# A fourth convolution product split into rounded and remainder parts, in a slot-scheduled sequence of attention and convolution

### Which function is being tuned?

```python
for idx in range(L):                                   # L = 8
    x = relu(conv3x3(x, conv_w[idx]) + conv_b[idx])    # 128 -> 128 channels, SAME
    seq = x.mean((-2, -1))
    ht, ct = dsu(seq, ht, ct)                          # small cell; hx, cx below are image 0's
    if idx != 0:
        k = k * dsu(k, hx, cx)[0]
        v = v * dsu(v.mean((-2, -1)), hx, cx)[0][..., None, None]
    # attention: x + softmax(q.k / sqrt(C)) . v ; x and its mean are appended to v and k
    x, k, v = attention(x, k, v)
```

### What was edited?

The even end product (m = 3) becomes a split product like the two middle ones. Its terms get planes of their own in `end_terms` (a ring of two, beside a ring of three for the odd terms). ScalarE rounds that plane to `end_hi` at the end of its step, and GpSimd makes `end_lo` at the beginning of its step, after `sum_done` of the task before, which is also what VectorE's seed waits for. The even taps are rounded and their remainder made during the preparation of weights; the streamed block holds the odd taps in f32 and the even ones as rounded and remainder parts, nine matrices instead of six. The ring of streamed weights goes from three to two and is filled one slot ahead instead of two. The history has 32 rows instead of 33, and nine of them, not seven, are scratch at first.

```diff
-HIST = 33
-SCRATCH_ROWS = 7
+HIST = 32
+SCRATCH_ROWS = 9
...
-W_RING = 3
+W_RING = 2
...
-        end_weight = [sb(f"end_weight{b}", [128, 6, 128]) for b in range(W_RING)]
+        end_weight = [sb(f"end_weight{b}", [128, 9, 128]) for b in range(W_RING)]
...
-        end_terms = [sb(f"end_terms{b}", [128, 2, PLANE]) for b in range(DEPTH)]
+        end_terms = sb("end_terms", [128, DEPTH + 2, PLANE])
+        end_hi = [sb(f"end_hi{b}", [128, PLANE], f32r) for b in range(2)]
+        end_lo = [sb(f"end_lo{b}", [128, PLANE], f32r) for b in range(2)]
...
             def store_weights(l):
-                sp.wait_ge(w_gathered, 3 * (l + 1))
-                sp.dma_start(end_weights[l], staged[:, l % 2].rearrange("p k o -> p (k o)")).then_inc(
+                sp.wait_ge(w_ready, 3 * (l + 1))
+                sp.dma_start(end_weights[l], staged[:, l % 2, 3:12].rearrange("p k o -> p (k o)")).then_inc(
                     w_stored[l % 2], 16)
...
-            for n in range(2):
-                stream(AT[n])
+            stream(TASKS[0])
...
-                if n is not None and n % 3 == 2:
-                    store_weights(n // 3)
-                if AT.get(slot + 2):
-                    stream(AT[slot + 2])
+                m = round_in(slot - 2)
+                if m is not None and m % 3 == 2:
+                    store_weights(m // 3)
+                if AT.get(slot + 1):
+                    stream(AT[slot + 1])
...
+                elif m == 3:
+                    w, hi, lo = end_weight[t.n % W_RING][:, :, :].bitcast(f32r), end_hi[t.n % 2], end_lo[t.n % 2]
+                    pairs = ((w[:, 3:6], hi), (w[:, 6:9], hi), (w[:, 3:6], lo))
                 else:
-                    pairs = ((end_weight[t.n % W_RING], end_terms[t.n % DEPTH]),)
+                    pairs = ((end_weight[t.n % W_RING], end_terms[:, t.n % DEPTH, :]),)
...
             def even_end(t):
-                pe.wait_ge(end_formed, t.number + 1)
-                pe.wait_ge(edges_formed, t.number + 1)
+                pe.wait_ge(end_rounded, t.number + 1)
+                pe.wait_ge(end_rest, t.number + 1)
...
             def round_weights(n):
                 l, r = n // 3, n % 3
                 act.wait_ge(w_formed, n + 1)
+                nc.scalar.activation(staged[:, l % 2, 6 + r].bitcast(f32r), staged[:, l % 2, r], ACT.Copy)
...
             def form_edges(t):
                 some(act, conv_done, done_by(t.n - DEPTH))
+                some(act, end_rest, done_by(t.n - 2))
...
+            def round_end(t):
+                some(act, conv_done, done_by(t.n - 2))
+                act.wait_ge(edges_formed, t.number + 1)
+                act.wait_ge(end_formed, t.number + 1)
+                nc.scalar.activation(end_hi[t.n % 2][:, :], end_terms[:, DEPTH + t.n % 2, :], ACT.Copy).then_inc(
+                    end_rounded, 1)
...
                 if near is not None:
                     form_edges(near)
+                    round_end(near)
...
             def rest_weights(n):
                 l, r = n // 3, n % 3
                 dve.wait_ge(w_rounded, n + 1)
+                nc.vector.tensor_tensor(staged[:, l % 2, 9 + r].bitcast(f32r), staged[:, l % 2, r],
+                                        staged[:, l % 2, 6 + r], ALU.subtract)
...
             def form_end(t):
                 some(dve, conv_done, done_by(t.n - DEPTH))
+                some(dve, end_rest, done_by(t.n - 2))
...
+            def rest_of_end(t):
+
+                if AT.get(t.n - 1):
+                    pool.wait_ge(sum_done, AT[t.n - 1].number + 1)
+                some(pool, conv_done, done_by(t.n - 2))
+                pool.wait_ge(end_rounded, t.number + 1)
+                nc.gpsimd.tensor_tensor(end_lo[t.n % 2][:, :], end_terms[:, DEPTH + t.n % 2, :],
+                                        end_hi[t.n % 2][:, :].bitcast(f32), ALU.subtract).then_inc(end_rest, 1)
...
+                cur, near = AT.get(slot), AT.get(slot + 1)
+                if cur is not None:
+                    rest_of_end(cur)
```

More of the change, by code:

```diff
@@ L220, in view @@
             return bass.AP(ap.tensor, ap.offset + shift if shift else ap.offset, [list(ap.ap[0])] + dims)
-        end_weight = [sb(f"end_weight{b}", [128, 6, 128]) for b in range(W_RING)]
-        end_weights = nc.dram_tensor("end_weights", (L, 128, 6 * 128), f32, kind="Internal").ap()
+        end_weight = [sb(f"end_weight{b}", [128, 9, 128]) for b in range(W_RING)]
+        end_weights = nc.dram_tensor("end_weights", (L, 128, 9 * 128), f32, kind="Internal").ap()
         w_hi = [sb(f"w_hi{l}", [128, 6, 128], f32r) for l in range(L)]
@@ L239, in conv_seq_kernel @@
         for name, size in (("identity", 128), ("middle", 256), ("halves", 512), ("outer", 128),
-                           ("half_middle", 128), ("conv_b", 128), ("w1", 128), ("w2", GATES * 2 * R), ("staged", 2 * 6 * 128),
+                           ("half_middle", 128), ("conv_b", 128), ("w1", 128), ("w2", GATES * 2 * R), ("staged", 2 * 12 * 128),
                            ("w_raw", 2 * C * TAPS)):
@@ L247, in conv_seq_kernel @@
         halves = pieces["halves"].rearrange("p (b m o) -> p b m o", b=2, m=2)
-        staged = pieces["staged"].rearrange("p (b k o) -> p b k o", b=2, k=6)
+        staged = pieces["staged"].rearrange("p (b k o) -> p b k o", b=2, k=12)
         conv_bias_raw = pieces["conv_b"][0:L, :]
@@ L316, in conv_seq_kernel @@
         edges_formed = sem("edges_formed")
+        end_rounded = sem("end_rounded")
+        end_rest = sem("end_rest")
         first_done = sem("first_done")
@@ L396, in prep_bank, with end_planes, end_gap @@
             return banks[:, 2 * PAIRS - (2 * n if n < 3 else 0), :]
+        def end_planes(t):
+            return end_terms[:, t.n % DEPTH:DEPTH + t.n % 2 + 1:DEPTH + t.n % 2 - t.n % DEPTH, :]
+        def end_gap(t):
+            return (DEPTH + t.n % 2 - t.n % DEPTH) * PLANE
         def planes(ap):
@@ L550, in product @@
                         mm = nc.tensor.matmul(
-                            bank[:, o0 * HALF:o1 * HALF], w[:, 3 * (m % 2) + row, :],
-                            terms[:, m % 2, (o0 + row - 1) * HALF:(o1 + row - 1) * HALF],
+                            bank[:, o0 * HALF:o1 * HALF], w[:, (3 * m if m < 2 else 0) + row, :],
+                            (terms[:, m] if m < 2 else terms)[:, (o0 + row - 1) * HALF:(o1 + row - 1) * HALF],
                             start=fresh and row == 1 and k == 0, stop=row == 2 and k == len(pairs) - 1,
@@ L725, in prepare @@
                     act.wait_ge(w_stored[l % 2], 16 * (l // 2))
-                nc.scalar.activation(staged[:, l % 2, r], taps[:, 2, :], ACT.Copy)
-                nc.scalar.activation(staged[:, l % 2, 3 + r], taps[:, 0, :], ACT.Copy)
+                nc.scalar.activation(staged[:, l % 2, 3 + r], taps[:, 2, :], ACT.Copy)
+                nc.scalar.activation(staged[:, l % 2, r], taps[:, 0, :], ACT.Copy)
                 nc.scalar.activation(middle[:, n % 2, :], taps[:, 1, :], ACT.Copy).then_inc(w_gathered, 1)
@@ L812, in form_edges @@
                 some(act, conv_done, done_by(t.n - DEPTH))
-                edge = view(end_terms[t.n % DEPTH][:, :, :], HALF - 1, [[PLANE - HALF + 1, 2], [HALF, H]])
+                some(act, end_rest, done_by(t.n - 2))
+                edge = view(end_terms[:, t.n % DEPTH, :], HALF - 1, [[end_gap(t) - HALF + 1, 2], [HALF, H]])
                 if t.layer:
@@ L904, in _ @@
             round_weights(2)
+            round_end(TASKS[0])
             for slot in range(SLOTS):
@@ L958, in form_end @@
                     nc.vector.tensor_tensor(
-                        view(end_terms[t.n % DEPTH][:, :, :], 0, [[PLANE + 1, 2], [HALF, H], [1, HALF - 1]]),
+                        view(end_terms[:, t.n % DEPTH, :], 0, [[end_gap(t) + 1, 2], [HALF, H], [1, HALF - 1]]),
                         view(both, 1, [[PLANE - 1, 2], [HALF, H], [1, HALF - 1]]),
@@ L964, in form_end @@
                 even, odd = source(t)
-                rows = end_terms[t.n % DEPTH][:, :, :].rearrange("p m (h j) -> p m h j", h=H)
+                rows = end_planes(t).rearrange("p m (h j) -> p m h j", h=H)
                 nc.vector.tensor_tensor(rows[:, 0, :, 0:HALF - 1], even[:, :, 1:HALF], even[:, :, 0:HALF - 1],
@@ L1135, in step @@
                 quad, lead, lead3 = QUADS.get(slot), leader(slot, 2), leader(slot, 3)
-                near = AT.get(slot + 1)
+                cur, near = AT.get(slot), AT.get(slot + 1)
+                if cur is not None:
+                    rest_of_end(cur)
                 if lead3 and lead3.layer:
```

### What did one profiled run look like?

One profiled execution on the slowest core, in us unless ns is written; L12 is line 12 of the kernel. 1 busy time (PEld: TensorE's weight loads), 2 busy tenths in 40 slices (PEclk: granted clock), 3 DMA queues, 4 the chain that ended last, 5 costly groups with the idle time before them and its releaser, 6 DMA issues.

```text
span 2183.9 us, 30626 instructions
## 1 busy us (share of the span) xinstructions
PE 2039.6 (93%) x9179; PEld 1545.5 (71%) x9179; DVE 1743.6 (80%) x3131; ACT 946.4 (43%) x2987; POOL 721.1 (33%) x1298
## 2 busy tenths in 40 slices
PE   8999947899999999999999999999999999999985
PEld 7777735667777777777777777777777777777754
DVE  5667635989877888889888888888888887788998
ACT  4554412334434444444444444444444444444332
POOL 2333312233333333333333333333333333333331
PEclk9999967999999999999999999999999999999998
DMA  5331101112212212222211221222112221111110
GB/s 170 89 93 59 37 22 37 44 52 66 64 61 66 66 52 66 66 66 66 66 58 56 69 61 64 66 66 66 59 59 66 66 73 59 51 59 52 51 51 37
DMA packets 49556, 136.33 MB, mean 62 GB/s; under 512 B 6314, under 2 KB 6388, under 8 KB 49396
## 3 DMA queue, kind: packets, MB, share of 16 engines
q1 hardware_dynamic: 49396, 134.38, 19.7%
HBM read 118.37 MB, written 15.99 MB: 62 GB/s over the span
## 4 chain that ended last, share of the span: by engine, by line
PE 83%; DVE 9%; issue 3%; POOL 2%; ACT 2%; DMA 0%; ACTq 0%; DVEq 0%; SPq 0%; POOLq 0%
PE banks L550 77%; DVE hist_all L998 5%; PE banks L596 3%; PE banks L651 2%; PE banks L639 1%; DVE banks L931 1%; DVE mid_terms L951 1%; DVE banks L998 1%; POOL mid_lo L1123 1%; PE banks L623 0%; DVE mid_terms L952 0%; ACT banks L835 0%; POOL state L1114 0%; POOL state L1116 0%; ACT first_product L803 0%
## 5 line engine op out<-in xcount | busy, mean ns | idle before, releaser
L550 PE MATMUL banks<-end_terms,end_weight 128*128 128x378 f32 (+1 forms) x3072 | 1043.0, 489 | 4.8 <-DVE banks L931 4.0
L1123 POOL TENSOR_TENSOR mid_lo<-mid_terms,mid_hi 128x392 fp32r<-128x392 f32 x512 | 541.7, 1079 | 951.2 <-ACT mid_hi L738 894.0
L550 PEld LDWEIGHTS banks<-end_terms,end_weight 128*128 128x128 f32 x3072 | 575.5, 191 | 352.2 <-issue 15.1
L550 PE MATMUL banks<-mid_hi,w_hi 128*128 128x378 f32 (+1 forms) x1536 | 617.9, 402 | 49.8 <-POOL mid_lo L1123 33.4
L550 PE MATMUL banks<-mid_lo,w_hi 128*128 128x378 f32 (+1 forms) x1536 | 525.5, 342 | 0.0
L550 PE MATMUL banks<-mid_hi,w_lo 128*128 128x378 f32 (+1 forms) x1536 | 524.7, 342 | 0.0
L931 DVE TENSOR_TENSOR banks<-first_product,banks 128x392 f32<-128x392 f32 x256 | 145.6, 569 | 304.4 <-PE banks L550 302.4
L998 DVE SCALAR_TENSOR_TENSOR hist_all<-hist_all,factors 128x784 f32<-128x784 f32 x351 | 379.3, 1081 | 7.2
L835 ACT ACTIVATE banks<-banks,conv_bias 128x784 f32<-128x784 f32 x217 | 192.5, 887 | 403.8 <-PE banks L550 403.8
L550 PEld LDWEIGHTS banks<-mid_hi,w_hi 128*128 128x128 f32 x1536 | 295.2, 192 | 90.7 <-issue 27.3
L998 DVE SCALAR_TENSOR_TENSOR banks<-hist_all,factors,banks 128x784 f32<-128x784 f32 x328 | 340.0, 1037 | 6.1
(11 more groups left out here) (88 smaller groups left out, 1276.9 us busy)
## 6 DMA issues: line engine op xcount, KB each, us to landing
end_weight<-end_weights SPq DMA_DIRECT2D x256, 384.0 KB, 3.0
x_in<-in_x SPq DMA_DIRECT2D x32, 392.0 KB, 3.6
out<-hist_all SPq DMA_DIRECT2D x32, 392.0 KB, 4.0
hist_all<-in_L_conv_conv_w SPq DMA_DIRECT2D x8, 576.0 KB, 4.4
end_weights<-hist_all SPq DMA_DIRECT2D x8, 384.0 KB, 4.4
hist_all<-in_L_conv_ih_w SPq DMA_DIRECT2D x1, 48.0 KB
hist_all<-in_L_conv_hh_w SPq DMA_DIRECT2D x1, 48.0 KB
hist_all<-in_L_conv_conv_b SPq DMA_DIRECT2D x1, 4.0 KB
```

Source lines behind the costliest of these rows:

```text
L550: mm = nc.tensor.matmul(bank[:, o0 * HALF:o1 * HALF], w[:, 3 * (m % 2) + row, :], terms[:, m % 2, (o0 + row - 1) * HALF:(o1 + row - 1) * H ...
L1123: nc.gpsimd.tensor_tensor(mid_lo[t.n % 2][:, m, :], mid_terms[t.n % 2][:, m, :], mid_hi[t.n % 2][:, m, :].bitcast(f32), ALU.subtract).then ...
```

### What were the times without the change?

| | before |
|---|---|
| median of 3 runs | 2188.42 us (2184.02 to 2188.48) |
| profiled execution, own time | 2185.77 us |
| its span | 2183.9 us |
| TensorE (PE) busy | 2039.6 us (93%) |
| weight loads (PEld) busy | 1545.5 us (71%), beside PE |
| VectorE (DVE) busy | 1743.6 us (80%) |
| ScalarE (ACT) busy | 946.4 us (43%) |
| GpSimd (POOL) busy | 721.1 us (33%) |
| mean granted TensorE clock | 0.973 |
| chain that ended last | PE 83%, DVE 9%, issue 3% |

### What was expected?

TensorE was taken to bound the kernel through its long middle. A saving of 103 us, less 12 us for VectorE sometimes holding TensorE and 7 us for an empty slot, gave 2104 us, between 2076 and 2146 us.

### What happened to the run time?

The edit cost 1.8% of the run time.

| | before | after |
|---|---|---|
| median | 2186.68 us (2184.02 to 2188.48, 4 runs) | 2225.01 us (2221.64 to 2229.03, 4 runs) |
| ratio | | 1.0177, 95% interval 1.0153 to 1.0201 |
| TensorE busy | 2039.6 us | 1981.8 us |
| VectorE busy | 1743.6 us | 1919.9 us |
| ScalarE busy | 946.4 us | 1075.3 us |

A forecast was written before the change was run, and what follows sets the result against it.

The forecast's parts named there:

- A split product takes 1.56 us, the f32 one 2.0 us, so 0.45 us is saved a slot: TensorE's even end product: nine matmuls every 0.173 us replace one f32 product, saving about 0.45 us a slot.
- 103 us over 228: Total TensorE saving claimed: 103 us over some 228 slots in which TensorE is the limit.
- The added operations lie beside the others, none on the path in a usual slot: ScalarE rounding, GpSimd subtraction of about 1.1 us, larger streamed block, two small weight operations: none on a usual slot's path.
- strongest rival: Shorter history leaves more empty early slots and VectorE, slowed by GpSimd, takes the rest: 2200 us; slower given 0.06.
- a dozen more empty slots: Part of the strongest rival: the shorter history leaves the plan about a dozen more empty slots in its early part.
- The subtraction runs beside VectorE's seed: GpSimd's added subtraction of about 1.1 us was placed beside VectorE's seed, off the path in a usual slot.
- VectorE needs 6.5 us of a slot of 7.3 us, for which 12 us are taken off: With slots cut from 7.75 to 7.3 us, heavy layers sometimes hold TensorE; no gain from 2000 us on; 12 us off.
- 7 us for an empty slot: Allowance of 7 us for an empty slot from 32 rows or 23 early rows, beside the gap at 273 to 328 us.

### Why was the prediction wrong?

The forecast was 2104 us (2076 to 2146) against 2187 us; the kernel took 2225.01 us.

**The main cause.** GpSimd's new subtraction of 128x392 elements per task lengthens VectorE's operations whose tensor inputs both lie in SBUF, when it is already running as they start. In the changed kernel the accumulation `hist_all<-hist_all,factors` took 1035 ns (median) where no remainder of GpSimd overlapped it and 1457 ns (mean) where one did; the same operation reading a PSUM bank took 1040 and 1038 ns. VectorE went from 1743.6 to 1919.9 us busy, with the instruction counts of these groups unchanged. TensorE's wait for VectorE's seed (the sum of the first product into the second bank) went from 4.0 to 40.6 us, and all of its idle time from 144.3 to 239.0 us. Cutting that subtraction to 14 columns, with everything else of the change in place, took the kernel from 2225.01 to 2147.34 us and VectorE to 1763.7 us. Adding a subtraction of that shape, on tiles that nobody reads, to the kernel before with 32 history rows took it from 2183.85 to 2240.15 us and VectorE from 1752.9 to 1902.2 us.

The Trainium skill, "SBUF — State Buffer", section "Who interferes with whom", states that a VectorE instruction with two SBUF inputs contends with a GpSimd instruction that reads SBUF, since they share a port pair that one of them holds, and that one with at most one SBUF input, outside the two-port modes, does not. The trace agrees on both sides: 1035 against 1457 ns with two SBUF inputs, 1040 against 1038 ns with one in PSUM.

Step by step:

- *A split product takes 1.56 us, the f32 one 2.0 us, so 0.45 us is saved a slot.* Right in kind, a third too large: 1.61 us against 1.95 us, 0.34 us. Half of the miss is the split product, whose nine matmuls are not all at the pace of 0.173 us. The other half is the f32 one: its 2.0 us had been found by taking 18 steps of 0.173 us off the length of the run of matmuls, but the first matmul behind an f32 product takes 0.47 us to the next start, and that time was counted as the f32 product's. Over 256 tasks the saving is some 87 us (0.34 x 256, an estimate), not 103 us over 228.
- *The added operations lie beside the others, none on the path in a usual slot.* This is the step that failed. GpSimd's subtraction stood in the sum only with its own 1.1 us, beside the path, and what it does to VectorE with nothing; the runs showed 156 us of VectorE's time (1919.9 against 1763.7 us with the subtraction cut) and 78 us of the kernel's (2225.01 against 2147.34 us). The prediction did name a VectorE "slowed by GpSimd", in its strongest rival and together with a dozen more empty slots, but had no term for it in the sum and gave a slower kernel 0.06. The dozen slots did not come (the plan has 271 slots in place of 270); the slowing did, and was enough.
- *The subtraction runs beside VectorE's seed,* which reads a PSUM bank and would not have been disturbed (570 ns without overlap, 564 ns with). It rarely did: 39.6 of its 336.2 us overlapped the seed, and 236 us overlapped operations on SBUF operands (75.0 us the end terms, 73.3 us the accumulation, 87.7 us the middle terms). It is released by ScalarE's rounding of the same terms, which ended 297.0 of 309.2 us of its idle time: half of the subtractions start 0.48 us or more behind the start of the seed that they were to lie beside, which takes 0.57 us, and a quarter start before it. An earlier release would not have been enough: the subtraction that nobody reads was released by the sum, started 0.10 us behind the seed's start (median), and still lay beside it for only 83.5 of 304.5 us.
- *VectorE needs 6.5 us of a slot of 7.3 us, for which 12 us are taken off.* This is where the failed step entered the sum: the 6.5 us were read from a kernel without the new operation. With it VectorE was busy 463.69 of 500 us in mid-kernel, 7.3 us of a slot of 7.87 us. The row that should have warned was in the profile before: `mid_terms<-hist_all` took 722 and 689 ns on average, and 559 ns in the instances that no GpSimd remainder overlapped.
- *7 us for an empty slot.* The one empty slot at 23 was there, but the kernel before with 32 rows and nine of scratch took 2183.85 us against 2183.59 us.

So the sum runs: with all three remainders of a task cut to 14 columns the kernel took 2109.12 us; the two middle remainders bring it to 2147.34 us, the new even one to 2225.01 us. That 2109.12 us lies close to the forecast is luck: that run leaves out the collisions of the middle remainders too, which the kernel before already had, and the saving was put too high. The middle remainders cost 38 us here, in part because they themselves come later (TensorE's waits for them fell from 41.7 to 25.5 us when they were cut); that the kernel before hid their collisions in VectorE's slack is likely but not shown.

The matter was VectorE's time, and not GpSimd's queue. With VectorE doing the subtraction, GpSimd went back to 733.8 us, VectorE stayed at 1895.5 us, and the kernel took 2204.16 us, slower than before; TensorE waited 61.6 us for the middle remainders, not less than in the changed kernel (54.0 us). In the changed kernel the new subtraction still held GpSimd past the rounding of the middle terms in 17 of 256 tasks, for 2.2 us altogether. ScalarE's rounding was worth about 9 us (2138.17 us with it and the remainder cut, 2147.34 us with the remainder alone). Not tried: the even remainder at a place of GpSimd's step where VectorE reads PSUM, and the kernel before without its middle remainders.

### What carries over to other kernels?

Work put on an engine with idle time is not free if it slows the engine that is next in line: price a GpSimd operation by the VectorE operations that it will overlap, and read from the trace, group by group, whether instances that overlap are longer than those that don't. When the busiest engine is relieved, take the second engine's load from the kernel as it will be, with the new meetings in it; here VectorE, busy 84% of mid-kernel before, was lengthened by 176 us while TensorE was relieved of some 87 us. An operation that is to run beside a particular other one has to be released by the same event, which is seen from what ended its idle time, and has to be the shorter of the two: 1.03 us do not fit beside a seed of 0.57 us.

### What did the runs show of the hardware?

- Which of the two is lengthened goes by which started first. In the changed kernel VectorE's end terms took 0.91 us in all 62 cases where they had started before the remainder that overlapped them, and 1.49 us (mean) in the 48 where a remainder was already running. The accumulation took 1.03 us in all 11 cases where it had started at least 25 ns before the remainder, and 1.86 to 1.90 us in 12 where the two started within 25 ns of each other. GpSimd's middle remainders took 1.02 us alone, 1.02 us where they started before every VectorE operation on SBUF operands that they met, and 1.42 us (means) where one of these had started before them.
- Short operations are held as well. GpSimd's remainder of 14 columns took 659 ns on average in the place of the even one and 236 ns in the place of the middle ones, in the run with all three cut. VectorE's `factors<-weights,inv_sum,state` on five columns took 226 ns (median) undisturbed and 805 ns (mean of 17) when a remainder overlapped it; all of that group went from 50.9 to 71.7 us.
- An f32 product of three matmuls of 378 and 392 columns took 1.93 us from start to start, and its split form of nine f32r matmuls 1.58 us (medians); the first f32r matmul behind an f32 product took 0.47 us to the next start, the later ones in the run 0.173 us.
